# Last stage of a decoder: TensorE's value products moved within the step, from its end to directly ahead of the mask and scores

## The edit

The block that makes the values of group `s - 3` stands behind the projections and ahead of the mask and scores of group `s`, in place of the end of the step. Its waits and its products are the same; nothing else is touched, on no engine.

```diff
                             nc.tensor.matmul(v_bank, own, w_qkv[:, 2 * INNER + c * BANK:2 * INNER + (c + 1) * BANK],
                                              start=True, stop=True).then_inc(v_filled.sem, 1)
+                        g = s - VALUES
+                        if 0 <= g < G:
+                            m, c = group(g)
+                            pe.wait_ge(moved.sem, moved.at(0, g + 1))
+                            if c % 4 == 0:
+
+                                j = g // 4
+                                pe.wait_ge(mid_in[j % 4].sem, mid_in[j % 4].at(j // 4, 2))
+
+                            until(pe, stored, g)
+                            given = flat_p[:, g % 3, :].rearrange("p (h r a q) -> p h r a q", h=2, r=2, a=2)
+                            for w0, w1_, r0, r1, a, own in ((0, 2, 0, 2, 0, vals[:, m % 3, 0, :]), (2, 3, 0, 1, 1, mid[:, m % 2, :]),
+                                                            (3, 4, 1, 2, 1, vals[:, m % 3, 1, :])):
+                                for h in range(2):
+                                    last = nc.tensor.matmul(heads[rows_of(h), w0 * QB:w1_ * QB], own[:, c * D + h * DH:c * D + (h + 1) * DH],
+                                                            given[:, h, r0:r1, a, :], start=True, stop=True)
+                            last.then_inc(summed.sem, 1)
                         g = s
                         if 0 <= g < G:
                             until_copied(pe, g)
...
                             last.then_inc(down_made.sem, 1)
                             held = [(down_added, n + 1)]
 
-                        g = s - VALUES
-                        if 0 <= g < G:
-                            m, c = group(g)
-                            pe.wait_ge(moved.sem, moved.at(0, g + 1))
...
-                            last.then_inc(summed.sem, 1)
```

## The program it belongs to

```python
def local_attention(q, k, v):            # per head; w = 32
    bk2, bv2 = (look(bk), look(bv))      # own window and the one before
    sim = jnp.einsum('bhwie,bhwje->bhwij', bq, bk2) * QK_SCALE
    sim = jnp.where(mask, -jnp.finfo(sim.dtype).max, sim)
    attn = jax.nn.softmax(sim, -1)
    return jnp.einsum('bhwij,bhwje->bhwie', attn, bv2)

def attn_layer(x, Wqkv, qs, ksc, Wo):
    q, k, v = jnp.split(x @ Wqkv, 3, -1)
    q, k = l2norm(q) * qs, l2norm(k) * ksc
    # rotary turn of q and k, with a scale by position
    return local_attention(q, k, v) @ Wo

def ffn_layer(x, g, bln, W1, b1, W2, b2):
    a, gate = jnp.split(layernorm(x, g, bln) @ W1 + b1, 2, -1)
    return a * jax.nn.gelu(gate, approximate=False) @ W2 + b2
```

## Where the time went without the edit

| what | value |
|---|---|
| median of three runs | 2800.47 us (2795.58 to 2803.43) |
| profiled execution, its own time | 2792.92 us |
| its span in the profile | 2791.1 us |
| TensorE's granted clock, mean over the span | 0.941 |
| PE busy | 2510.5 us, 90% of the span |
| DVE busy | 1776.8 us, 64% |
| ACT busy | 1530.3 us, 55% |
| POOL busy | 1364.9 us, 49% |

### One profiled run, no edit

The page is one execution under the profiler, slowest core; times in us unless marked ns, Lnnn a source line. Parts: engine busy times, 40 slices in busy tenths (PEclk is TensorE's granted clock), DMA queues, the critical chain, the costliest instruction groups (busy, mean ns, idle before and its releaser), DMA issues. The chain is left out here.

```text
span 2791.1 us, 57927 instructions
## 1 busy us (share of the span) xinstructions
PE 2510.5 (90%) x20585; PEld 1594.0 (57%) x20585; DVE 1776.8 (64%) x4074; ACT 1530.3 (55%) x4979; POOL 1364.9 (49%) x1981
## 2 busy tenths in 40 slices
PE   6899978988989988978559999789999999999997
PEld 3555544645655655646444555446666666666665
DVE  4566655545656755555554555478887888778884
ACT  2455544622756755633224555357667776777664
POOL 0344443400536642420003444388878878788873
PEclk8899998998998999999777999899999999999998
DMA  2000000000000010000010000101011011101000
GB/s 72 1 1 1 1 9 1 10 27 14 2 5 1 2 34 1 1 6 1 8 29 1 1 1 1 52 20 36 24 32 35 24 36 32 36 24 43 25 22 11
DMA packets 45711, 47.85 MB, mean 17 GB/s; under 512 B 11947, under 2 KB 31413, under 8 KB 45430
## 3 DMA queue, kind: packets, MB, share of 16 engines
q1 hardware_dynamic: 45430, 44.18, 5.7%
HBM read 31.05 MB, written 0.52 MB: 11 GB/s over the span
## 5 line engine op out<-in xcount | busy, mean ns | idle before, releaser
L1033 DVE TENSOR_REDUCE negmax<-scores 128x1 f32<-128x508 f32 (+4 forms) x512 | 212.5, 467 | 212.4 <-PE scores L918 181.1
L1013 POOL TENSOR_TENSOR l_xattn_probs<-l_xattn_probs,rowinv 128x512 f32<-128x512 f32 x128 | 130.4, 1040 | 421.1 <-DVE rowinv L1025 421.1
L2277 ACT ACTIVATE net_probs<-bank,net_negmax 128x96 f32<-128x96 f32 x768 | 251.6, 340 | 112.0 <-DVE net_negmax L2413 111.0
L1013 POOL TENSOR_TENSOR lora_probs<-lora_probs,rowinv 128x508 f32<-128x508 f32 (+1 forms) x256 | 149.6, 618 | 245.0 <-DVE rowinv L1025 245.0
L2331 POOL TENSOR_TENSOR net_rope<-net_rope,net_sin_parts 128x512 f32<-128x512 f32 x192 | 244.5, 1273 | 10.4 <-DVE net_sin_parts L2383 10.4
L2339 POOL TENSOR_TENSOR net_probs<-net_probs,net_inverse 128x384 f32<-128x384 f32 x192 | 158.8, 827 | 119.7 <-DVE net_inverse L2409 118.0
L2352 POOL TENSOR_TENSOR net_rope<-net_rope,net_head_inv 128x512 f32<-128x512 f32 x192 | 201.4, 1049 | 7.5 <-POOL net_head_inv L1882 0.9
L124 DVE COPY turned<-flip 128x512 f32<-128x512 f32 (+3 forms) x280 | 163.1, 583 | 65.2 <-PE flip L945 52.1
L739 DVE TENSOR_REDUCE negmax<-scores 128x2 f32<-128x256 f32 (+2 forms) x192 | 157.6, 822 | 64.0 <-PE scores L647 34.5
L918 PE MATMUL scores<-kT,qM 64*128 64x512 f32 (+2 forms) x768 | 190.3, 572 | 6.1 <-ACT kT L122 2.5
L986 ACT ACTIVATE lora_probs<-scores,negmax 128x508 f32<-128x508 f32 (+1 forms) x256 | 117.8, 472 | 138.4 <-DVE negmax L1033 137.6
(11 more groups left out here) (435 smaller groups left out, 6551.9 us busy)
## 6 DMA issues: line engine op xcount, KB each, us to landing
net_w_qkv<-in_L_ffn_Wqkv SPq DMA_DIRECT2D x12, 768.0 KB, 6.0
net_vals_between<-net_vals SPq DMA_DIRECT2D x48, 192.0 KB, 2.5
net_w_out<-in_L_ffn_Wo SPq DMA_DIRECT2D x6, 512.0 KB, 4.3
net_vals_between<-net_vals SPq DMA_DIRECT2D x48, 64.0 KB, 2.0
moe_w<-in_L_ffn_w13T SPq DMA_DIRECT2D x8, 256.0 KB, 2.7
net_w<-in_L_ffn_W SPq DMA_DIRECT2D x6, 341.0 KB
moe_w<-in_L_ffn_w2T SPq DMA_DIRECT2D x8, 128.0 KB, 2.4
ctx_tok<-in_ctx SPq DMA_DIRECT2D x1, 768.0 KB, 6.6
```

The source lines that it names most:

```text
L1013: last = nc.gpsimd.tensor_tensor(own, own, rowinv[:, u * tail + w:u * tail + w + 1].to_broadcast([P, k1 - k0]), ALU.mult)
L1033: last = nc.vector.tensor_reduce(negmax[:, u * tail + w:u * tail + w + 1], scores[:, 2 * qt + h, k0:k1], AX.X, ALU.max, negate=True)
L2277: last = nc.scalar.activation(prob_blocks(g)[:, w, :], score_blocks(g)[:, w // 2, w % 2, :], ACT.Exp, bias=maxima[:, g % 4, w:w + 1], accu ...
```

## Forecast, written ahead of the run

No single engine was taken to fill a step; GpSimd had the most work, with a ring behind it. Of 99 us of score delay 26 us stay, put at 25 us, giving 2825 us, between 2785 and 2865 us.

## Measured

The edit cost 2.1% of the run time.

The changed kernel takes 2856.91 us (median of four runs, 2854.21 to 2860.59) against 2798.02 us for the kernel before beside it (2793.9 to 2803.43): a ratio of 1.021, with a 95% interval of 1.0189 to 1.0231. It is slower by 59 us. The span of the profiled execution grew from 2791.1 to 2852.4 us, by 61.3 us, and nearly all of that lies between the first and the last maximum of the last stage.

What follows compares the result with a forecast made beforehand.

Steps and rivals of the forecast that it cites:

- a longer ring: Last stage: scores, maximum, exponentials, q and k copy, back to scores; now the scores also wait for heads copy and values.
- 99 us of delay: Last stage: scores starting 0.64 us later in odd and 0.39 us in even steps, over 96 steps of each kind.
- only 26 us stay: Last stage: part of the 99 us that costs time, by GpSimd's waits for reciprocals in 51 of 192 steps.
- The premise: Last stage: GpSimd has the most work, and a later score only costs where GpSimd has no backlog.
- an odd step loses 0.64 us and an even one 0.39 us: Last stage: later start of the scores behind heads copy and values, read in one step of each kind.
- the stated range: Whole kernel: the forecast time was to lie between 2785 and 2865 us.
- a share put far too low: Last stage: share of the 99 us passed on, taken as 51 of 192, the steps where GpSimd waits for reciprocals.
- Faster through ScalarE: Last stage: early values end ScalarE's 104.1 us of waits; 2766 us if a third reaches the end; faster had chance 0.21.

Runs made afterwards that it cites:

- The wait alone: The kernel before, values still at the end of the step, with the scores of step s also waiting until the heads of group s - 4 are copied; 2825.81 us, ratio 1.0113.

## Review

### Why the prediction had the side right and the size wrong

The main cause. The values may start only when ScalarE has copied the heads of the group before out of the bank that all groups share, and the change puts the scores behind the values. ScalarE makes that copy as the first work of its next step, so behind everything that its present step holds. Once in a job that is a table load of 1.28 us and two Gelu instructions; there TensorE stands still for 2.01 us, and the step grows from 4.08 to 5.96 us. Three kernels show it. The wait alone, added to the kernel before with no work moved, cost 26.8 us in these steps and the ones after them and made the median 28 us longer. The change with ScalarE's copy moved ahead of its feed-forward work took 2805.17 us instead of 2856.91 us, with TensorE's new order kept. The change with the values put back only in the step after the Gelu took 2829.49 us. The last two each bring back 28.6 of the 43.8 us that the Gelu's step and the next had lost, spread differently over the two steps.

That the change adds no work but puts the scores on a longer ring, through the values and the heads copy: right. TensorE's new wait for the heads copy is 78.4 us, 72 times, where the kernel before had none ahead of the scores. What was left out is the Gelu and its table load among the work that the heads copy stands behind.

That of 99 us of delay only 26 us stay, since GpSimd has the most work and waits for the reciprocals in only 51 of 192 steps: this is the step that failed, and it alone makes the forecast too small. 25 us were forecast and 59 us measured. Nothing of what the scores lost was taken up at GpSimd: over the stage they came 55.4 us later, and GpSimd's wait rose by 55.5 us, from 118.0 to 173.5 us, and from 51 to 90 times. With the wait alone added, it rose by 27.9 us, to 145.9 us, where the median rose by 28 us. The premise does not hold either. In the last stage not GpSimd has the most work but TensorE, by the profile before the change: of 945 us it was busy for 911.1 us, GpSimd for 763.4 us (where matmuls end is modelled in the profile, so TensorE's figure is approximate). Nor was TensorE often waiting, as the prediction had it; it stood still for 33.9 us, and for 100.6 us in the same length of time in the changed kernel. In the step with the Gelu it worked without a gap, so a wait put there had nothing to hide in: 2.01 us of standing still made the step 1.88 us longer. That this lack of slack is why all of the delay came through is read from these rows and was not tried by itself.

That an odd step loses 0.64 us and an even one 0.39 us, 99 us over all steps: mis-sized as well, but to the other side. Both sizes were read in two neighbouring steps, of the shift and of the turning of z, and multiplied by 96 each. The loss is not spread: summed over the stage, steps 1 and 6 of each job of eight grew by 42.6 and 24.5 us, while steps 0, 3, 4 and 5 together became 13.5 us shorter. The step with the Gelu costs 1.88 us, not 0.39 us. Its rows could be had before: the heads copy ended at 2224.68, 1.15 us behind the start of the scores, and the kernel with the wait alone lost 1.21 us in that step. The time still fell inside the stated range, and that is partly luck: a delay put too high and a share put far too low made up for each other in part.

Faster through ScalarE, whose 104.1 us of waiting for the values would end: that wait did end, and bought almost nothing; the squares behind it wait for TensorE's projections, and this wait rose from 41.9 to 104.2 us. TensorE makes the projections behind the feed-forward work in either order. Some gain is there, 13.5 us in the four other steps, in every kernel with early values (10 to 14 us). In step 5 the trace shows it on TensorE itself: from one mask to the next it works without a gap in both kernels, and the same instructions take 4.56 us before (2240.24 to 2244.80) and 4.36 us after (2261.77 to 2266.13). Why they take less in the new order no run isolates.

The step of the token shift costs 25.0 us with the next one, a smaller cost of another make-up. The wait alone did nothing here (-0.7 us), yet with the heads copied ahead of the shift's own copy 15.7 of the 25.0 us came back. The trace of one step of the shift in the changed kernel has three pieces: the transposes for the shift start 0.32 us later after the scores than before, since VectorE is later with its sum; the v projection then waits 0.37 us for VectorE's rotary products, a gap which the values had filled before; and the values wait 0.20 us for the heads copy. That these pieces make up the 9.3 us which stay when the heads are copied early is read from the trace and was not tried by itself. The rest of the Gelu's pair, 15.2 us with the heads copied early, is by the trace the same kind of wait one step on: the exponentials are late behind the second table load, the heads copy follows them, and TensorE waits 0.94 us for it.

What was not tried: two buffers for the heads, so that the values need not wait for the copy of the group before. The bank has room for a second half, but all eight banks of the stage are in use. The Trainium skill, in "PSUM — Partial Sum Buffer" (PSUM bank collisions raise a hardware error), says that two engines may not touch the same bank and partition quadrant at the same time, also at different columns; no run here shows that. By that rule a second half of the same bank would still need the wait.

### What to carry to other kernels

Before a piece of work is moved ahead of something that many wait for, follow each of its waits to the engine that ends it, and look at what stands in that engine's list ahead of the release, in every kind of step and not in an ordinary one: here one step in eight, with a table load and a Gelu, gave the largest loss. If the move is wanted, move the release with it: the copy placed ahead of the long work brought back 52 of 59 us. And before a delay is counted as absorbed, look in the profile of that stage for the engine that hardly ever stands still: a wait added to it, here to TensorE with 33.9 idle of 945 us, had no slack to vanish in, whatever share of the steps another engine waits in.

### What the runs showed of the hardware

A change of ScalarE's table cost its 1.28 us and hardly anything beside: the last exponential's sum ended at 2222.10, the load ran from 2222.12 to 2223.40, and the Gelu began at 2223.42.

```profile
2221.89 0.21 ACT L2277 ACTIVATION_READ_ACCUMULATOR net_probs<-bank,net_negmax 128x1 f32 x1
2222.12 1.28 ACT L2309 ACT_TABLE_LOAD   x1
2223.42 0.47 ACT L2309 ACTIVATE net_gelu<-bank,net_layer_cols 85x256 f32<-85x256 f32 x1
```

The Trainium skill, in "ScalarE: Activation LUTs" (What ACT_TABLE_LOAD costs), has the same 1283 ns for the load and adds a drain of about 1380 ns, 2.66 us for each switch. The load agrees with the rows; the drain does not appear as time of its own here, where the switch takes 1.32 us from the end of the sum to the start of the Gelu, and the measurement decides.
